# First half of a fused four-layer kernel: the late turns' order on VectorE, PE and ScalarE, the scatter loop, and the order of loads and stores

### What does this kernel compute?

```python
x = x + L0_gnn(layernorm(x), adj, ...)      # adj @ x + bias, gated by sigmoids of x @ w, ReLU
x = x + L0_ffn(layernorm(x), W1, b1, Wg, bg, Wd, bd)
x = x + L1_gnn(layernorm(x), adj, ...)      # two graph layers, then LSTMs over windows of 1 to 4 nodes
x = x + L1_ffn(layernorm(x), router_w, w1, w2, w3)   # top-2 of 8 experts
```

```python
H = gelu(xf @ W1 + b1)                      # 8192 x 512
probs = softmax(H @ Wg + bg)                # 8 experts
assign = argmax(probs)
out = probs[assign] * (H @ Wd[assign] + bd[assign])
```

### What was edited?

`RANK_BANK` puts the ranks of part 1 into bank 7 and not bank 1; `LG_BANK` puts the logits of groups 11 to 14 into banks 4 and 5, so that PE's wait before them is for an earlier `b1_store`. VectorE's list for turns 4 to 7 is reordered. The last turn's norm (tiles 56 to 63) is shared: VectorE finds mean and 1/std in turn 5 (`last_stats`), ScalarE normalises tiles 56 to 59 (`last_norm`), VectorE 60 to 63. The exponentials of part 1 move from turn 6 to the first step of b2, beside those of part 2, and `weights` of part 1 behind `rows` of part 2. The pause goes from `scatter_b` (the gathers keep theirs). On SyncE's queue load 3 no longer has store 1's predecessor ahead of it: load g is followed by store g-3, and the last three stores come at the end. PE waits for one `b1_store` less before `hidden(0)` and for the last before `rank` of part 2.

```diff
+        RANK_BANK = (1, 7, 7)
+        LG_BANK = {11: 4, 12: 5, 13: 4, 14: 5}
+        EXP_READY = {(0, 0): 1, (0, 1): 4, (0, 2): 4, (1, 0): 1, (1, 1): 3, (1, 2): 5}
+        EXP_DONE = {(0, 0): 2, (0, 1): 5, (0, 2): 6, (1, 0): 2, (1, 1): 4, (1, 2): 6}
...
             def b2_both(g, k, u):
                 b2_load(g, u)
-                b2_store(g - 2, k - 1, u)
+                b2_store(g - 3, k, 1 - u)
...
-            b2_load(0, 0)
-            b2_load(1, 1)
-            run_pairs(sp, 2, B2_READY[0], b2_both)
+            for g in range(B2_READY[0]):
+                b2_load(g, g % 2)
+                if g >= 3:
+                    b2_store(g - 3, g // 2, (g - 3) % 2)
...
-                    pause()
                     pool.indirect_dma_start(
                         out=sorted_in, ...
...
+            def last_norm(first):                       # ScalarE
+                act.wait_ge(a_ln7, 1)
+                for t in range(first, first + 2):
+                    ins = act.activation(XN[:, t, :], X[:, t, :], ACT.Identity, scale=RSTD[:, t:t + 1], bias=NMR[:, t:t + 1])
+                ins.then_inc(rb_xn_act, 1)
...
+                    if c < 2 and p == NA - 2:           # ScalarE, after Gelu c of group 2p+1
+                        last_norm(NTILE - 8 + 2 * c)
+                    if c == 2 and p + 1 < NA:
+                        b1_copy(2 * p + 2)
                     if c == 2 and p in CHOICE_TURNS:
-                        route_copies(0, rb, CHOICE_TURNS[p], bank[1])
-                    if c >= 2 and p + 1 < NA:
-                        b1_copy(2 * p + c)
-                if p in CHOICE_TURNS:
-                    route_exp(0, rb, CHOICE_TURNS[p])
+                        route_copies(0, rb, CHOICE_TURNS[p], bank[RANK_BANK[CHOICE_TURNS[p]]])
+                    if c == 3 and p + 1 < NA:
+                        b1_copy(2 * p + 3)
+                if p in CHOICE_TURNS and p < NA - 2:
+                    route_exp(0, rb, 0)
...
+                        route_exp(0, rb, 1)             # ScalarE, first step of b2
                         route_exp(0, rb, 2)
...
             def b1_logits(b):                           # PE
+                if b in (11, 12):
+                    pe.wait_ge(a_mul, NA)
+                elif b > 12:
+                    pe.wait_ge(rb.st, {13: 12, 14: 13, 15: 11}[b])
+                    if b == NG - 1:
+                        pe.wait_ge(rb.ranks_sb, 2)
...
-                if p in CHOICE_TURNS:
-                    rank(0, rb, CHOICE_TURNS[p], bank[1])
                 if p + 1 < NA:
                     b1_transposes(b + 2)
+                if p == NA - 2:
+                    pe.wait_ge(rb.st, 11)
+                if p in CHOICE_TURNS:
+                    rank(0, rb, CHOICE_TURNS[p], bank[RANK_BANK[CHOICE_TURNS[p]]])
                 b1_up(b + 1, 3)
...
-            pe.wait_ge(rb.st, NG)
             pe.wait_ge(w_in, W_ALL)
             transposes4(0, 0, r2, xs, (b2_in[0], 16))
+            pe.wait_ge(rb.st, NG - 1)
```

More of the change, by code:

```diff
@@ L508, in _ @@
             run_pairs(sp, B2_READY[1], NB2, b2_both)
-            for g in range(NB2 - 2, NB2):
+            for g in range(NB2 - 3, NB2):
                 b2_store(g, g // 2, g % 2)
@@ L837, in route_exp @@
                 w = space[layer, half]
-                act.wait_ge(r.flat, 2 * half + 1)
+                act.wait_ge(r.flat, EXP_READY[layer, half])
                 act.activation(w.exps, w.exps, ACT.Exp).then_inc(r.flat, 1)
+            def last_norm(first):
[3 more added lines that the diff above has]
+                ins.then_inc(rb_xn_act, 1)
             b1_copy(0)
@@ L1142, in b1_transposes @@
             def b1_transposes(b):
-                pe.wait_ge(rb.xn, b // 2 + 1)
+                if b == NG - 2:
+                    pe.wait_ge(rb_xn_act, 2)
+                else:
+                    pe.wait_ge(rb.xn, b // 2 + 1)
                 pe.wait_ge(z_xt, min(8 + 4 * (b // 2), 2 * NA) - 1 + b % 2)
@@ L1571, in b1_store @@
                 rows = LG[:, 4 * b:4 * b + 4, :]
-                dve.tensor_reduce(rows, bank[7][:, :].rearrange("p (j c q) -> p j q c", c=KH, q=QUAD)[:, :, 0:E, :],
+                source = bank[LG_BANK.get(b, 7)]
+                dve.tensor_reduce(rows, source[:, :].rearrange("p (j c q) -> p j q c", c=KH, q=QUAD)[:, :, 0:E, :],
                                   AX_X, ALU.add).then_inc(b1_sum, 1)
@@ L1647, in __init__ @@
                 def __init__(self, layer, b, r, K, tiles, staged):
-                    self.w, self.b, self.r, self.K = space[layer, b], b, r, K
+                    self.w, self.b, self.r, self.K, self.layer = space[layer, b], b, r, K, layer
                     self.lo, self.hi = tiles
@@ L1704, in weights @@
                     if part == 0:
-                        dve.wait_ge(self.r.flat, 2 * self.b + 2)
+                        dve.wait_ge(self.r.flat, EXP_DONE[self.layer, self.b])
                         L(dve.tensor_reduce(den, ex, AX_X, ALU.add))
@@ L1894, in _, with last_stats @@
                     for b, tiles in enumerate(BATCHES)]
+            def last_stats():
+                lo, hi = NTILE - 8, NTILE
+                dve.wait_ge(a_st2, NA)
+                ln_finish(lo, hi)
+                dve.scalar_tensor_tensor(NMR[:, lo:hi], MEAN[:, lo:hi], -1.0, RSTD[:, lo:hi], ALU.mult,
+                                         ALU.mult).then_inc(a_ln7, 1)
             for p in range(NA):
-                if p > 0:
+                if p == 5:
+                    b1_store(2 * p - 1)
+                if p > 0 and p not in (5, 6, 7):
                     b1_store(2 * p - 2)
@@ L1901, in _ @@
                     in_b[CHOICE_TURNS[p]].begin()
-                if p == NA - 1:
+                if p == NA - 2:
+                    norm_tiles(NTILE - 4, NTILE, rb.xn)
+                    in_b[0].weights(0)
+                    in_b[0].table()
                     for part in range(3):
                         in_b[1].counts(part)
-                if p + 1 < NA:
+                    b1_store(2 * p)
+                if p + 1 < NA - 1 and p != 5:
                     b1_norm(p + 1)
@@ L1917, in _ @@
                     in_b[1].rows(0)
-                    in_b[1].carries()
+                if p > 1 and p != 5 and p not in CHOICE_TURNS:
+                    b1_store(2 * p - 1)
                 if p < 2:
@@ L1924, in _ @@
                     z_gate(3 + p)
-                if p - 1 in CHOICE_TURNS and CHOICE_TURNS[p - 1] == 0:
+                if p == 4:
+                    b1_store(2 * p)
                     for part in range(3):
@@ L1929, in _ @@
                     in_b[0].rows(0)
-                if p - 2 in CHOICE_TURNS and CHOICE_TURNS[p - 2] == 0:
-                    in_b[0].weights(0)
-                    in_b[0].table()
+                    b1_norm(p + 2)
+                if p == 5:
+                    last_stats()
+                    b1_store(2 * p)
             b1_store(NG - 2)
-            in_b[1].weights(0)
+            b1_store(NG - 1)
             in_b[1].table()
-            b1_store(NG - 1)
             in_b[2].begin()
+            in_b[1].carries()
             dve.wait_ge(w_in, W_ALL)
@@ L1992, in _ @@
             in_b[2].rows(0)
+            in_b[1].weights(0)
             in_b[2].weights(0)
```

16 lines of the change are left out of this document (10 added, 6 removed).

### Where does the old version spend its time?

How to read it: one execution, slowest core, us unless ns; L and a number is a source line. 1 busy time by engine, 2 the same in 40 slices (tenths; PEclk the granted TensorE clock), 3 DMA queues, 4 the chain that set the end, 5 groups by cost and what they waited for, 6 DMA issues and landing times.

```text
span 1080.7 us, 17601 instructions
## 1 busy us (share of the span) xinstructions
PE 995.4 (92%) x5432; PEld 702.9 (65%) x5433; DVE 602.6 (56%) x1832; ACT 626.1 (58%) x1156; POOL 489.6 (45%) x756
## 2 busy tenths in 40 slices
PE   5688987889998989999999999999999999999992
PEld 2333433567776844465478545644899999999992
DVE  6975797611136435655586677444747654444465
ACT  4576865434342467665433776656677776666660
POOL 5661247761371631000022005773543777777762
PEclk9799999899999999999999999999999999999996
DMA  9860001242242221000000000112121232332566
GB/s 284 343 258 1 1 15 48 70 122 86 77 126 59 77 78 64 0 1 1 0 1 1 1 1 33 53 48 68 39 61 48 74 97 74 93 95 73 198 226 199
DMA packets 79876, 86.29 MB, mean 80 GB/s; under 512 B 10114, under 2 KB 65970, under 8 KB 79026
## 3 DMA queue, kind: packets, MB, share of 16 engines
q1 hardware_dynamic: 67250, 59.28, 17.4%
q0 software_dynamic: 12544, 25.98, 7.5%
HBM read 40.64 MB, written 44.58 MB: 79 GB/s over the span
## 4 chain that ended last, share of the span: by engine, by line
PE 78%; DVE 13%; ACT 4%; issue 2%; DMA 1%; POOL 1%; ACTq 0%; DVEq 0%; SPq 0%; POOLq 0%
PE bank L1380 17%; PE bank L1407 15%; PE bank L1387 9%; PE bank L1417 8%; PE bank L1256 5%; PE bank L1131 5%; PE bank L1296 2%; PE bank L1324 2%; PE bank L1157 2%; PE bank L1097 2%; PE bank L1313 1%; PE bank L1285 1%; PE bank L1397 1%; DVE sb_R L1507 1%; PE bank L1305 1%
## 5 line engine op out<-in xcount | busy, mean ns | idle before, releaser
L1380 PE MATMUL bank<-sb_R,sb_wih_sb 128*128 128x512 f32 (+2 forms) x504 | 197.9, 543 | 1.5 <-issue 1.2
L956 ACT ACTIVATE sb_R<-bank,sb_lb_sb 128x512 f32<-128x512 f32 (+2 forms) x252 | 153.5, 634 | 72.7 <-PE bank L1387 64.0
L703 POOL DMA_INDIRECT expert_out<-sb_R,sb_slot_row x136 | 134.3, 988 | 86.6 <-ACT sb_R L979 44.9
L1380 PEld LDWEIGHTS bank<-sb_R,sb_wih_sb 128*128 128x128 f32 x504 | 95.3, 190 | 96.8 <-issue 75.7
L2193 DVE TENSOR_TENSOR sb_R<-sb_R,bank 114x384 f32<-114x384 f32 x136 | 75.3, 554 | 136.6 <-ACT sb_R L1013 90.6
L1013 ACT ACTIVATE sb_R<-bank 114x384 f32<-114x384 f32 x136 | 66.8, 491 | 101.8 <-PE bank L1407 98.1
L1417 PE MATMUL bank<-sb_BIG,sb_R 114*128 x816 | 113.9, 276 | 0.5 <-DVE sb_R L2122 0.5
L1387 PE MATMUL bank<-sb_R,sb_whh_sb 128*128 128x512 f32 (+2 forms) x288 | 111.1, 529 | 0.0
L606 POOL TENSOR_TENSOR sb_ln_p<-sb_ST 128x8 f32<-128x8 f32 (+2 forms) x14 | 3.4, 240 | 237.4 <-DVE sb_ST L1622 160.9
L678 POOL DMA_INDIRECT expert_in<-sb_R,sb_dest_i x64 | 66.4, 1037 | 84.4 <-DVE sb_dest_i L1732 63.0
L1417 PEld LDWEIGHTS bank<-sb_BIG,sb_R 114*128 114x128 f32 x816 | 101.8, 192 | 0.7 <-issue 0.7
(11 more groups left out here) (303 smaller groups left out, 1691.6 us busy)
## 6 DMA issues: line engine op xcount, KB each, us to landing
sb_XS<-expert_in SPq DMA_DIRECT2D x17, 528.0 KB, 4.0
expert_in<-sb_R SPq DMA_DIRECT2D x17, 512.0 KB, 6.4
sb_R<-expert_out SPq DMA_DIRECT2D x6, 1024.0 KB, 8.4
sorted_in<-sb_R SPq DMA_DIRECT2D x9, 512.0 KB, 5.5
sb_XS<-sorted_in SPq DMA_DIRECT2D x18, 256.0 KB, 3.1
sorted_out<-sb_R SPq DMA_DIRECT2D x18, 256.0 KB, 2.4
sb_X<-x SPq DMA_DIRECT2D x8, 512.0 KB, 7.5
out<-sb_X SPq DMA_DIRECT2D x6, 512.0 KB, 4.5
```

The lines of the kernel that those rows point to most:

```text
L703: pool.indirect_dma_start(out=expert_out, out_offset=bass.IndirectOffsetOnAxis(ap=slot_row[:, i:i + 1], axis=0), in_=yd[i // 8 % RING][:, ...
L956: act.activation(gb[s][k][:, 0:c], bank[4 * s + k][:, 0:c], funcs[k], bias=lb_sb[:, (p - 1) * GATES + k:(p - 1) * GATES + k + 1]).then_inc ...
L1380: mm = pe.matmul(bank[4 * s + k][:, 0:c].rearrange("p (w b) -> p w b", b=GH), wih_sb[:, p - 1, k * P:(k + 1) * P], xin, start=True, stop=( ...
```

### How long did it take before?

| what | us |
|---|---|
| median of three runs | 1082.03 |
| profiled execution, its own time | 1082.45 |
| span of its trace | 1080.7 |
| PE busy | 995.4 (92% of the span) |
| ScalarE (ACT) busy | 626.1 (58%) |
| VectorE (DVE) busy | 602.6 (56%) |
| GpSimd (POOL) busy | 489.6 (45%) |

### What was predicted before the run?

PE, busy 92% of the span, sets b2's pace from group 4 on; load 4's path and PE's path, both ending at 220.1, start it 11.8 us earlier: 1082.45 - 11.8 = 1070.65, stated as 1070.5 us, range 1065.5 to 1076.5.

### What happened to the run time?

The kernel now needs 0.94% less time.

The changed kernel takes 1072.34 us (median of 8 runs, 1070.61 to 1077.18) against 1081.89 for the kernel before in the same comparison (8 runs, 1079.58 to 1087.01). The ratio is 0.9906 [0.9886, 0.9926]: 10.2 us of 1081.89, with 8.0 and 12.3 as the ends of the interval. Forecast were 11.8 us and 1070.5. The interval holds 11.8 us, so the times alone do not show that anything is missing; the trace does.

What follows compares the result with a forecast made beforehand.

Steps and rivals of the forecast that it cites:

- What sets the start of group 4: In b2, load 4 behind part 1's scatters and `dest_i` (6.1 us earlier), meeting PE's path: group 4 starts 11.8 us earlier.
- Scatters: GpSimd's scatters without the pause: 1.26 us each in place of 1.353, 2.1 us saved per 24.
- Rival B: Scatters go at their bare 0.96 us: gain 16.7 us, 1065.5 us; chance 0.10.
- rival C: Part 1's unpaused scatters are held up by VectorE, 2.26 us each: group 4 12 us later, 1094 us; chance 0.04.
- The PE path: `hidden(0)` starts 6.1 us earlier, still at the low clock (6.66 us); PE reaches group 4 near 220.1 without idling.
- Rival A: PE's clock stays low through the products of groups 0 and 1: 3.8 us lost, gain 8, 1074.5 us; chance 0.17.
- The price of the queue's new order: On PE's path to group 4, leaving the queue entries in their old order would cost 3.82 + 1.9 us.
- What was to cost nothing: In b2: added exponential (0.4 us), weights 1 before store 0 (0.9 us) and moved stores were to cost no time.
- Rival D: The shift is swallowed later by something that does not move with PE: 1080 to 1082 us; chance 0.06.

Runs made afterwards that it cites:

- e1: Changed kernel with the pause (memset and wait) back ahead of each scatter: 1074.68 us, ratio to the kernel before 0.9908.
- e4: Kernel before with only the pause taken out of `scatter_b`: 1086.01 us, ratio to the kernel before 1.0009.
- e6: Changed kernel with five added matmuls, results unused, ahead of PE's wait for load 4: 1072.32 us, ratio to the kernel before 0.9885.
- e11: Changed kernel with weights of part 0 behind the last store and three filler matmuls ahead of the wait for load 4: 1069.98 us, ratio to before 0.9879.
- e2: Changed kernel with the old queue order, store 0 ahead of load 3: 1072.83 us, ratio to the kernel before 0.9898.
- e7: Changed kernel with VectorE's weights of part 0 moved behind the last store: 1073.58 us, ratio to the kernel before 0.9895.
- e9: Changed kernel with the last norm (tiles 56 to 63) wholly on VectorE: 1075.25 us, ratio to the kernel before 0.9916.
- e10: Changed kernel with the exponentials of part 1 back in turn 6: 1071.24 us, ratio to the kernel before 0.9882.
- e12: Changed kernel with the old queue order, weights of part 0 behind the last store, and four filler matmuls ahead of load 3: 1070.78 us, ratio to before 0.9888.
- e8: Changed kernel with weights of part 0 behind the last store and five filler matmuls ahead of the wait for load 4: 1070.6 us, ratio to before 0.9871.
- e3: Kernel before with the new queue order alone: 1080.49 us, ratio to the kernel before 0.997.
- e5: Kernel before with the new queue order and without the scatters' pause, VectorE's list unchanged: 1074.84 us, ratio to the kernel before 0.9919.

### Why was the prediction right, and where it was not?

- **What sets the start of group 4.** Right: load 4, behind part 1's scatters, behind `dest_i`. Counted from the first mark, `dest_i` of part 1 was to be written at 43.1 (184.5 - 141.36) and was at 43.3 (184.17 - 140.84): 5.9 us earlier for 6.1. Load 4 was to go at 75.1 and went at 75.35. VectorE's list, worked out piece by piece from distances of starts, held to 0.2 us. Load 4 then landed 3.0 us after its issue, not the 3.6 that the sum used, so group 4 started 78.34 us behind the mark, 0.4 ahead of the forecast 78.8 (220.14 - 141.36).
- **Scatters.** 1.268 us for 1.26, and 1.349 with the pause in e1: the issue gap of 0.30 stays where the 0.28 was, and only 0.08 to 0.09 goes. Rival B falls. For part 0 I took 2.1 us, and it was more: there the average fell from 1.486 ((185.19 - 151.02)/23) to 1.331 ((181.35 - 150.74)/23), 3.6 us: some 2 for the pause, and one scatter of about 2 us instead of two beside VectorE's full-width instructions. e4, with VectorE's list unchanged, has 1.335 there, so the list is not needed for it. Of the rule in the Trainium skill, GPSIMD Engine Reference, section Specifications (GpSimd is slowed by VectorE's instructions with two SBUF inputs), the trace shows that much: the scatter at 157.42 took 1.93 beside finish 7 and those of part 1 took 0.96. It did not carry rival C: in e4 and in the changed kernel part 1's loop runs at 1.267 and 1.268.
- **The PE path: the step that failed.** The prediction said that both paths end at 220.1, that "PE is not idle ahead of it, so the clock stays up". PE was there at 214.33, 5.8 us too early; 0.5 of it lies ahead of the first mark, and the other 5.2 come from two terms. Counted from the mark, load 0 went at 42.74 and not 44.5, so `hidden(0)` began at 47.03 and not 49.2 (2.2 us); and with 0.53 and 0.78 us of idle time ahead of it, it ran in 3.67 us and not 6.66 (3.0 us). I had left it at the low clock "since PE idles longer before it than it did". It idled less: 0.53 us and not 2.65 ahead of the transposes, as load 0 came early and PE was ready for it at 185.93, not at 184 to 185. PE then waited 4.85 us for load 4, and group 4 took 9.78 us and not 7.45. Of these 2.33 us, 1.87 are in the products and the rest in the transposes; less the 0.4 by which the group started early, they are the 1.9 that is missing (position 88.12 for 86.23). The granted clock of 0.50 and 0.65 in that stretch, and 1.00 in e6 and e11 with PE's wait filled, show that it is the clock. Rival A's mechanism happened, at a place that it did not name and for 2.3 of its 3.8 us. That the forecast time still held is in part luck: load 4's path was right, and an error of 5.2 us in the other path, which ended earlier, could cost no more than what the clock took.
- **The price of the queue's new order.** It was given as 3.82 + 1.9 us ("Without the reordering of queue entries"). e2 shows 0 or a little less in the changed kernel: what counts is the later of the two paths' ends and not the sum of the edits, and the PE path had the 4.85 us to spare that PE waited for load 4.
- **What was to cost nothing** did: store 0 went at 206.93, and no later store delays PE, which is busy without a gap to the end of b2; the two exponentials end by 194.98, and `hidden(1)`'s first Gelu comes at 196.89 by PE's own pace (0.63 of wait for PE). Part 2's ranks came at 193.19, 11.9 us earlier and not 6.2, with PE's gain at `hidden(0)`.
- **Rival D** falls: group 5's transposes are 10.4 us earlier and the span ends 8.4 earlier, and the 2.0 between are no more than executions of one stretch differ by (839.42 to 843.85).

Left open: what decides how much of `hidden(0)` runs at 1.2 GHz. By PE's idle time ahead of the transposes before it (0.7 to 0.8 us more follow in each), the seven traces with 0 to 0.82 us all have 3.67 us (e2, e7, e9, e10, e12, changed, e11). Those with more are slow, but in no order: 5.37 after 1.00 (e6) and 1.25 (e8), 6.69 after 2.63 (e3), 6.66 after 2.65 (before), 5.23 (e4) and 6.54 (e5) after 2.83, 6.13 after 2.93 (e1). No run changed this wait alone.

### What carries over to other kernels?

When two paths end at one point, write down the end of each with every term of the change in it: a saving on one moves its wait to the next meeting, and edits that look like a sum are a maximum. A wait before a stage can also change that stage's clock, so don't take a stage's length as kept when its wait changes; a few matmuls whose result nobody reads can hold the clock through a wait, and cost nothing if they end before it does. Compare traces between two marks that enclose the change: what lies outside of them differed by up to 4.7 us between executions.

### What was not expected of the hardware?

- A short wait can cost as much in clock as in waiting. From the transposes of the group that waited to those of the next it is 7.45 us at the full clock. After 1.21 (e3) and 1.39 us (e11) of idle time it was 0.3 us more; after 1.80 (e1) 1.9, after 2.91 (e4) and 3.05 (e10) 1.7, after 3.48 (e7) 1.5, after 3.82 (before) 1.9, after 3.89 (e2) 1.8, after 4.24 (e9) 3.1, after 4.85 (changed) 2.3. From 1.80 us on, the loss does not follow the length of the wait.
- A memset and a wait for it between two scatters add 0.08 us to a period of 1.27, as the issue gap of 0.30 is there without them.
- Two table loads around two exponentials on ScalarE took 3.16 us from first to last (193.10 to 196.26), with the exponential starting 0.02 us behind the load.
